# A transformer layer on eight cores: wider weight staging, one output buffer in the last layer norm, and the rope tables loaded later

**Trace summary.** How to read it: one execution, slowest core, us unless ns; L and a number is a source line. 1 busy time by engine, 2 the same in 40 slices (tenths; PEclk the granted TensorE clock), 3 DMA queues, 4 the chain that set the end, 5 groups by cost and what they waited for, 6 DMA issues and landing times.

```text
span 5800.4 us, 70643 instructions; the slowest of 8 cores (5758.8 to 5800.4 us)
## 1 busy us (share of the span) xinstructions
PE 3977.2 (69%) x20400; PEld 1859.4 (32%) x20400; DVE 1942.3 (33%) x4374; ACT 1700.4 (29%) x3728; POOL 452.6 (8%) x821
## 2 busy tenths in 40 slices
PE   0566676666666666655767788578785777858786
PEld 0233232233333333332333333233332333423333
DVE  2222224444444444433332332233222222233323
ACT  0111100055554545541003322223222222223322
POOL 0000000000000000000001111111111111111111
PEclk9877788787877878777888999799997899989998
DMA  4111121000000000013107776577765787767865
GB/s 120 52 33 37 50 66 33 14 5 9 8 6 10 5 9 7 3 41 119 44 29 218 220 218 219 174 216 222 209 218 174 192 209 212 223 178 226 224 220 177
DMA packets 274123, 673.71 MB, mean 116 GB/s; under 512 B 42784, under 2 KB 51488, under 8 KB 269664
## 3 DMA queue, kind: packets, MB, share of 16 engines
q1 hardware_dynamic: 198864, 340.67, 20.5%
q0 software_dynamic: 67408, 310.69, 17.9%
q10 hardware_dynamic: 7488, 17.83, 1.1%
HBM read 652.01 MB, written 16.78 MB: 115 GB/s over the span
## 4 chain that ended last, share of the span: by engine, by line
DMA 36%; PE 33%; issue 11%; DVE 11%; ACT 8%; DVEq 1%; SPq 0%; ACTq 0%; POOL 0%; POOLq 0%
DMA stg_gp<-up_l 23%; PE pD L1176 6%; PE pPT L585 5%; PE pOP L965 4%; DMA stg_sy<-down_c 4%; PE pQA L495 3%; ACT Ebuf L870 3%; PE pO L819 3%; ACT PTsb L842 3%; DVE ubf L245 2%; DMA stg_gp<-down_c 2%; PE pPT L835 2%; PE pS L782 2%; PE pS L793 1%; DVE stats L800 1%
## 5 line engine op out<-in xcount | busy, mean ns | idle before, releaser
L1105 PE MATMUL pU<-OX,ubf 128*128 128x512 bf16 x2816 | 743.0, 424 | 372.5 <-DVE ubf L245 371.8
L1176 PE MATMUL pD<-h_fm,dbf 128*128 128x512 bf16 x2816 | 656.8, 392 | 152.2 <-ACT dbf L236 102.2
L1096 PE MATMUL pG<-OX,gbf 128*128 128x512 bf16 x2816 | 648.2, 384 | 119.1 <-ACT gbf L236 119.1
L245 DVE CAST ubf<-stg_gp 128x768 bf16<-128x768 f32 x528 | 271.9, 515 | 1218.3 <-DMA stg_gp<-up_l 1209.8
L236 ACT CAST gbf<-stg_sy 128x512 bf16<-128x512 f32 x704 | 409.9, 615 | 722.4 <-DMA stg_sy<-gate_l 720.8
L1105 PEld LDWEIGHTS pU<-OX,ubf 128*128 128x128 bf16 x2816 | 290.6, 107 | 820.1 <-issue 586.6
L819 PE MATMUL pO<-PTsb,vtm 128*128 128x128 bf16 x2176 | 238.6, 239 | 316.4 <-ACT PTsb L842 310.9
L1176 PEld LDWEIGHTS pD<-h_fm,dbf 128*128 128x128 bf16 x2816 | 275.8, 100 | 515.8 <-issue 227.7
L1096 PEld LDWEIGHTS pG<-OX,gbf 128*128 128x128 bf16 x2816 | 277.9, 99 | 460.5 <-issue 136.2
L230 POOL DMA_DIRECT2D stg_gp<-up_l x528 | 290.6, 551 | 1499.0 <-DVE ubf L245 1409.4
L842 ACT CAST PTsb<-pPT 128x512 bf16<-128x512 f32 (+3 forms) x640 | 313.2, 525 | 274.5 <-PE pPT L835 273.4
(11 more groups left out here) (133 smaller groups left out, 3785.0 us busy)
## 6 DMA issues: line engine op xcount, KB each, us to landing
stg_sy<-gate_l SPq DMA_DIRECT2D x704, 256.0 KB, 5.1
stg_gp<-up_l POOLq DMA_DIRECT2D x352, 384.0 KB, 4.9
stg_sy<-down_c SPq DMA_DIRECT2D x320, 256.0 KB, 4.5
stg_gp<-down_c POOLq DMA_DIRECT2D x192, 384.0 KB, 4.4
stg_gp<-up_l POOLq DMA_DIRECT2D x176, 256.0 KB, 5.7
stage<-x SPq DMA_DIRECT2D x64, 256.0 KB, 3.2
xst<-x POOLq DMA_DIRECT2D x16, 1024.0 KB, 5.1
stg_gp<-down_c POOLq DMA_DIRECT2D x64, 256.0 KB, 4.9
```

The costliest lines, as they stand in the source:

```text
L245: e.tensor_copy(d[:, a:a + cc], tiles[i][:, 0:cc]), inc=cP)
L1096: P.op("tensor", lambda e, wi=wi, d=d, gc0=gc0: e.matmul(pG[wi][:], gbf[wi][:, d * 128:(d + 1) * 128], OX[:, d * S + gc0:d * S + gc0 + 512 ...
L1105: P.op("tensor", lambda e, wi=wi, d=d, gc0=gc0: e.matmul(pU[wi][:], ubf[wi][:, d * 128:(d + 1) * 128], OX[:, d * S + gc0:d * S + gc0 + 512 ...
L1176: P.op("tensor", lambda e, di=di, hh=hh, jj=jj, ii=ii: e.matmul(pD[di][:], dbf[hh][:, jj * 128:(jj + 1) * 128], h_fm[:, ii * 512:(ii + 1) ...
```

**Starting point.**

- time, median of 3 runs: 5846.91 us (5809.98 to 5886.34)
- the profiled execution's own time: 5802.0 us
- its span on the slowest core: 5800.4 us
- TensorE matmul busy: 3977.2 us (69%)
- VectorE, ScalarE busy: 1942.3 us (33%), 1700.4 us (29%)
- mean granted TensorE clock of the eight cores: 0.858 to 0.863
- DMA rate over the span: 116 GB/s
- DMA rate in the second half, by slices of 1/40: mostly 174 to 226 GB/s
- chain that ended last: DMA, TensorE, VectorE, ScalarE: 36%, 33%, 11%, 8%
- the up weights' transfers alone on that chain: 23%

**Reference program.**

```python
# hidden_states: 8 x 2048 x 2048 float32, one sequence of 2048 tokens per core
q_a = x @ q_a_w.T                              # 2048 -> 1536
q = rmsnorm(q_a, q_a_ln_w) @ q_b_w.T           # -> 16 heads x (128 nope + 64 rope)
q_pe = q_pe * cos + rotate_half(q_pe) * sin    # rope tables
...                                            # keys, values, causal softmax
x = _layernorm(x + attn @ o_w.T)
g = (x @ gate_w.T) * gate_s                    # 2048 -> 5632
u = (x @ up_w.T) * up_s                        # 2048 -> 5632
out = ((silu(g) * u) @ down_w.T) * down_s      # 5632 -> 2048
x = _layernorm(x + out)
```

**Modification.** Three things. In the query stage, the loads and casts of the rope tables stand behind the first of six groups of query weights and not ahead of it. In the feed-forward stage, the staging slots are 1024 columns wide: two slots of 768 on the GpSimd queue and three of 512 on the SyncE queue before. In the layer norm at the end of a group, the two output buffers become one, and the four tiles of 128 tokens are worked one after the other, where before they went in two pairs with the steps of a pair interleaved.

```diff
@@ query stage @@
-                load_cast(cos_fm2_in, cosf, 0, S)
-                load_cast(sin_fm2_in, sinf, 0, S)
-                load_cast(rotT_in, cRotT, 0, 128)
-                fm2_ld = cW.n
+                fm2_ld = None
...
                 for grp in range(4):
                     q_group(qbn_g, grp, [4 * grp + j for j in range(4)], False)
+                    if grp == 0:
+                        load_cast(cos_fm2_in, cosf, 0, S)
+                        load_cast(sin_fm2_in, sinf, 0, S)
+                        load_cast(rotT_in, cRotT, 0, 128)
+                        fm2_ld = cW.n
...
@@ feed-forward stage @@
-            outst = [sbF("outst0", [128, D], F32), sbF("outst1", [128, D], F32)]
+            outst = [sbF("outst0", [128, D], F32)] * 2
...
-            lc_gp = mk_path(sbF, "gp", "gpsimd", "vector", slot_cols=768)
-            lc_sy = mk_path(sbF, "sy2", "sync", "scalar", nslots=3, slot_cols=512)
+            lc_gp = mk_path(sbF, "gp", "gpsimd", "vector")
+            lc_sy = mk_path(sbF, "sy2", "sync", "scalar", nslots=3)
...
-                for pair0 in (0, 2):
-                    tcs = (pair0, pair0 + 1)
...
+                for tc in range(4):
+                    t_abs = grp * 4 + tc
                     P.w("vector", vE, x2tm_ready)
...
+                    P.wf("scalar", out_free[tc % 2])
+                    P.op("scalar", lambda e, tc=tc: e.activation(
+                        outst[tc % 2][:], x2tm[:, tc * D:(tc + 1) * D], AF.Square,
+                        bias=stats[:, 11:12], accum_out=stats[:, 12:13]), inc=sAct)
...
+                    P.op("gpsimd", lambda e, t_abs=t_abs, tc=tc: e.dma_start(
+                        out=out_hbm[t_abs * 128:(t_abs + 1) * 128, :], in_=outst[tc % 2][:]),
+                        inc=dOut, k=16)
+                    out_free[0] = out_free[1] = (dOut, dOut.n)
```

More of the change, by code:

```diff
@@ L148, in build_program @@
         dOut = P.sem("dOut")
-        dOut2 = P.sem("dOut2")
         dDump = P.sem("dDump")
@@ L1199, in build_program @@
                 h_free = (tMM, d_mm)
-                for pair0 in (0, 2):
-                    tcs = (pair0, pair0 + 1)
-                    bs = {tc: 10 + 6 * (tc % 2) for tc in tcs}
+                for tc in range(4):
+                    t_abs = grp * 4 + tc
                     P.w("vector", vE, x2tm_ready)
[L1204 to L1208, removed]
-                    P.w("vector", vStat, vStat.n)
[L1210 to L1215, removed]
+                    P.op("vector", lambda e, tc=tc: e.reduce_sum(
+                        stats[:, 10:11], x2tm[:, tc * D:(tc + 1) * D], axis=AX), inc=vStat)
+                    P.w("vector", vStat, vStat.n)
+                    P.op("vector", lambda e: e.tensor_scalar_mul(
+                        stats[:, 11:12], stats[:, 10:11], -1.0 / D), inc=vStat)
+                    P.op("vector", lambda e: e.tensor_scalar_mul(
+                        stats[:, 14:15], stats[:, 10:11], 1.0 / D), inc=vStat)
                     nm_done = vStat.n
@@ L1234, in build_program @@
+                    P.w("vector", sAct, sAct.n)
+                    P.op("vector", lambda e: e.tensor_scalar(
+                        stats[:, 13:14], stats[:, 12:13], 1.0 / D, EPS_LN,
+                        op0=ALU.mult, op1=ALU.add), inc=vStat)
                     P.w("vector", vStat, vStat.n)
[L1235 to L1238, removed]
+                    P.op("vector", lambda e: e.reciprocal(stats[:, 13:14], stats[:, 13:14]), inc=vStat)
@@ L1239, in build_program @@
                     P.w("scalar", vStat, vStat.n)
[L1240 to L1263, removed]
+                    P.op("scalar", lambda e: e.activation(
+                        stats[:, 13:14], stats[:, 13:14], AF.Sqrt), inc=sAct)
@@ new lines, in build_program @@
+                    P.w("vector", sAct, sAct.n)
+                    P.op("vector", lambda e, tc=tc: e.tensor_scalar(
+                        outst[tc % 2][:], x2tm[:, tc * D:(tc + 1) * D],
+                        stats[:, 14:15], stats[:, 13:14],
+                        op0=ALU.subtract, op1=ALU.mult), inc=vE)
+                    apply_done = vE.n
+                    P.w("gpsimd", vE, apply_done)
+                    P.op("gpsimd", lambda e, t_abs=t_abs, tc=tc: e.dma_start(
+                        out=out_hbm[t_abs * 128:(t_abs + 1) * 128, :], in_=outst[tc % 2][:]),
+                        inc=dOut, k=16)
@@ L1264, in build_program @@
+                    out_free[0] = out_free[1] = (dOut, dOut.n)
                 x2tm_free = (vE, vE.n)
             P.w("gpsimd", dOut, dOut.n)
-            P.w("gpsimd", dOut2, dOut2.n)
             P.w("gpsimd", dDump, dDump.n)
```

**Effect.** Run time went down by 7.9%.

The changed kernel takes 5401.24 us in the median of 10 runs (5355.21 to 5630.14). The kernel before, run beside it, takes 5892.53 us (5806.76 to 5975.31). The ratio is 0.9213, with a 95% interval of 0.9147 to 0.9280. In some executions the cores of a die have a lower granted clock and take longer; both medians hold such runs, and the ratio leaves out those in which one die was clearly slower than the other. The profiled execution has a span of 5353.4 us, against 5800.4 before.

A forecast was written before the change was run, and what follows sets the result against it. The prediction took the gate and up passes to be bound by the round trip of the up weights' staging slots, not by work. Its sum was 5847 - 334 - 76 + 48 = 5485 us, given as 5490, between 5380 and 5710.

The forecast's parts named there:

- Up weights as the limit, a round trip per pass: Gate and up passes: up weights' two slots bind; a pass falls from 10.7 to 8.7-8.8 us, saving 334 us.
- The work in a pass: Gate and up passes: of 10.7 us for a pass before, 7.9 us are work.
- Down passes: Feed-forward down passes: deeper staging should save half of the 152.2 us of idle time, 76 us.
- Norm: Each group's layer norm: four chained tiles take 40 us instead of about 28, costing 48 us over four groups.
- Tables: Query stage: rope tables move behind the first query group; nothing counted for it.
- The strongest way to no gain: Feed-forward passes: transfers already bandwidth-limited, pass stays 10.7 us; norm's 48 and tables' some 15 us leave 5910 us.

**Why the prediction was right, and where its sum was off.**

**The main cause.** The changed kernel takes 7.9% less time (ratio 0.9213) because the staging slots of both weight paths now hold enough of the next pass. The gate and up passes fell from 9.95 to 7.73 us each, 391 us of the 447 between the two spans. With the up path's slots alone put back to 768 columns, the one comparable run took 5820.3 us against 5815.15 before: no gain. With the gate path's slots alone put back to 512 columns a pass took 9.18 us, which keeps about a third of the gain in the passes, and the wait moved to the gate matmuls; the ratio was 0.9871, and 0.98 in the one run whose granted clock was that of the kernel before. With the same staged bytes cut into pieces of 512 columns the ratio was 0.9125: the gain is the depth of the staging, not the size of a transfer. The whole gain needs both paths, for each holds a pass back.

**The forecast** was 5490 us from 5847, in a range of 5380 to 5710. The median of 5401.24 lies in it, and the gain forecast, 357 us, compares with 447 between the spans. The mechanism was named rightly for the up path: bound by the round trip of its slots, not by work. Two things were luck. The forecast held only the up path for a limit in these passes; the gate path stood just behind it, and widening the up slots alone would have brought 136 us there and not 334. The change widened both. And the pass was taken too long both before (10.7 us for 9.95) and after (8.7 to 8.8 for 7.73), so that the difference, 1.9 us, came out nearer to the 2.2 measured than either. Point by point:

*Up weights as the limit, a round trip per pass: right, with the size off twice.* The prediction took 10.7 us for a pass before, from the busy and idle time of the gate and up matmuls over the whole span, 1882.8 us. The four stretches of passes are only 1751.6, so a pass took 9.95. Of the 131 us too many, about 99 are idle time outside these stretches, mostly the waits at the start of each group behind the norm, and about 32 are busy time counted twice, where the end of one group of matmuls overlaps the start of the next in the profile. From this comes the second error, the rest of a slot's turn. The prediction had 7.1 us a turn, with 4.9 of transfer and 2.2 beside it. Followed slot by slot in the trace, a turn took 6.54 us in the mean: 5.27 from the start of the issue to the landing, 0.15 until the cast started, 0.51 of cast and 0.60 until the next issue on the slot, so 1.3 us beside the transfer. In the kernel after, a turn took 7.55 us, 6.20 to the landing (6.5 was forecast) and 1.35 beside it; the pass took 7.73 with the groups' starts. The step that was off is this term of the sum: 334 us forecast, 391 measured. A pass now holds 7.1 us of matmuls, so little is left for still deeper staging.

*The work in a pass: the matmuls became shorter, and this was no gain on top.* The prediction did not count on it. Of the 391 us, 279 are idle time of TensorE that went (393 to 114 us), and 112 are matmuls that became shorter (1358.6 to 1246.1 us). What made them shorter is TensorE's clock after a wait. The timeline of one pass in the kernel before (start us, us, instruction, idle before):

```profile
5328.58 3.62 PE L1096 MATMUL pG<-OX,gbf 128*128 128x512 bf16 x16
...
5334.54 5.30 PE L1105 MATMUL pU<-OX,ubf 128*128 128x512 bf16 x16 [2.34 <-DVE ubf L245]
...
5339.67 3.62 PE L1096 MATMUL pG<-OX,gbf 128*128 128x512 bf16 x16
```

The view by windows of the kernel before gives these matmuls' granted clock (third number from the end):

```profile
5334.50:5339.70 5.20, 5.16 (x17) 2.05 (x18) 1.76 (x4) 2.33 (x4) 1.09 (x2) 0.67 0.85 267
5339.70:5345.30 5.60, 3.59 (x17) 1.45 (x15) 1.18 (x3) 0.62 (x1) 0.56 (x1) 1.00 0.80 233
```

The kernel after, one pass by the timeline:

```profile
4960.52 3.61 PE L1106 MATMUL pU<-OX,ubf 128*128 128x512 bf16 x16 [0.63 <-DVE ubf L244]
```

and that stretch by windows:

```profile
4960.50:4964.10 3.60, 3.58 (x17) 1.68 (x18) 1.17 (x2) 2.57 (x3) 0.54 (x1) 1.00 0.81 246
```

After 2.34 us of idling, sixteen matmuls took 5.30 us, at a granted clock of 0.67: part of them at 1.2 GHz and part at 2.4. After 0.63 us of idling they took 3.61, all at 2.4 GHz. Before, 57 of the 176 groups of up matmuls took over 4.5 us, each behind a wait, and 5 after; other waits as long left the clock at 2.4 GHz. The Trainium skill ("TensorE: Matmul & The Clock Gate", Part 1) says that the array falls to 1.2 GHz when it has been idle and returns to 2.4 when busy; the trace agrees, with 0.67 behind the longer wait and 1.00 behind the shorter.

These slower matmuls did not make the passes longer, as the slots' turn holds no matmul. The kernel with both paths' slots narrow again shows it, with two groups of passes on one core, by windows (after the length, TensorE's matmul time; the granted clock is again third from the end):

```profile
3755.80:4187.40 431.60, 334.93 (x1409) 140.78 (x1410) 129.76 (x222) 129.58 (x223) 74.33 (x134) 0.94 0.76 218
4454.00:4885.60 431.60, 382.19 (x1408) 151.96 (x1408) 129.82 (x222) 130.17 (x223) 73.06 (x134) 0.79 0.77 219
```

At a granted clock of 0.79 and not 0.94 the matmuls took 47 us more, and the 44 passes 431.6 us both times. So the split in 279 and 112 tells where TensorE's time went, and the cause of both parts is the slots' turn.

*Down passes: right, and a little low.* Half of their 152.2 us of idle time was forecast to go, 76 us; 70.4 went, and the stage became 93.2 us shorter, the rest being mostly shorter matmuls (656.8 to 620.6 us busy). The gate path's three slots of 1024 columns hold the whole first half of the down weights (2816 columns), and the 102.2 us of waiting for ScalarE's casts are gone. The second half, through two slots, is still waited for (74.3 us). Here too the gate path alone brings nothing: with the GpSimd queue's slots back at 768 columns that wait was 135.7 us and the stage took 863.0, as long as before.

*Norm: right in direction, too dear.* Four tiles in a chain were forecast at 40 us, and 38.6 to 41.3 were measured from the first reduction to the next gate matmul (in the last group, to the end). The forecast put a tile's store at about 5 us; in the kernel after it landed in 4.2 (median). But the two pairs were forecast at 28 us before, and took 31.9 to 33.2: there too the second pair waited for a store, and the gate weights had to be cast behind it. The cost is 28.8 us over four groups, not 48. With all slots as before and only the norm and the tables changed, the same stretch cost 38 us more than before, in the mean of the cores, and the kernel's ratio was 1.0120 (1.0024 to 1.0216).

*Tables: nothing, as forecast.* The first query matmul starts at 680.7 us and not at 692.9, the first scores at 1138.8 and not at 1137.4: what the start gained was given back behind the first group. The 8.6 us more up to the feed-forward stage are the choice of core: over the eight cores its first gate matmul starts at 3055.4 to 3075.2 us before and 3053.8 to 3072.1 after, in the mean at 3062.7 and 3062.4.

*The strongest way to no gain, transfers already limited by bandwidth:* it did not come. At 204 to 223 GB/s in the passes, a share of 0.76 to 0.79, the DMA engines had room, and went to 274 to 280. With the same staged bytes in pieces of 512 columns they reached 286 at a share of 0.93.

**What to carry to other kernels.**

Where a wait for loaded weights ends most of an engine's idle time, divide the pieces of one pass by the staging slots and multiply by the time from one issue on a slot to the next (transfer, cast and reissue): that is the pass, as long as it exceeds the work. Do it for every path that feeds the pass, since the next one may stand just behind the first. Take the pass's length from a stretch of passes alone. The matmuls behind the wait may become shorter too, but in a pass that the slots bind this is no gain on top. Bytes of SBUF for staging were worth far more here (391 us in the passes) than a second output buffer with its interleaved norm (29 to 38 us).

**What was not expected of the hardware.**

Half the size of a transfer cost nothing as long as the staged bytes stayed: transfers of 256 KB landed in 6.0 us and moved 280 to 286 GB/s, those of 512 KB in 6.2 us at 274 to 280. The Trainium skill ("DMA: Bandwidth & Descriptors", Rules for kernel authors) asks for at least 1 MiB per transfer for the most bandwidth. No run here staged weights in pieces that large; between 512 and 256 KB, with several transfers under way on two queues, nothing was lost: the ratio was 0.9213 with the large ones and 0.9125 with the small.

The time to landing depends on what the other queue moves. With the up path at 512 KB a transfer, a gate transfer of 256 KB landed in 6.0 us, where it took 5.1 beside up transfers of 384 KB. But those up transfers of 512 KB landed in 6.9 us beside gate transfers of 256 KB, and in 6.2 beside gate transfers of 512 KB. So it is not simply the bytes under way, and what sets it is not shown here.
